# Product-key experts: the three 16-bit parts of the weighted one-hot columns made by GpSimd in one operation instead of by VectorE and GpSimd

## The chip, the cores and the metric

The kernel runs on one core of one Trainium2 chip. The metric is the device time of one execution in microseconds (us). The median of three runs of the kernel before is 5242.01 us (5241.64 to 5245.91).

## The reference, cut to what matters

The program is a chain of eight blocks over 32 images of 113 tokens with 256 features. The change lies in the last block, a product-key expert layer. For every token it scores two sets of 64 keys in 8 heads, keeps the best 8 of each, forms the 64 sums, keeps the best 8 of those, and so has 64 chosen experts of 4096 with a score each. Each expert is one row of a down table and one row of an up table:

```python
xn = _rmsnorm(x, norm_w)
q = (xn @ w_q.T).reshape(b, t, H, 2, DK)
sim1 = jnp.einsum('bthd,hkd->bthk', q[..., 0, :], keys[:, :, 0, :])
sim2 = jnp.einsum('bthd,hkd->bthk', q[..., 1, :], keys[:, :, 1, :])
s1, i1 = jax.lax.top_k(sim1, K)
s2, i2 = jax.lax.top_k(sim2, K)
...
fs, pk = jax.lax.top_k(all_sc, K)
fi = jnp.take_along_axis(all_idx, pk, axis=-1)
...
hidden = jax.nn.gelu(jnp.einsum('btd,bthkd->bthk', xn, wd), approximate=False)
hidden = hidden * jax.nn.relu(fs)
return jnp.einsum('bthk,bthkd->btd', hidden, wu)
```

## The kernel before

The kernel doesn't gather the rows of the tables. It computes all 4096 experts densely for each pair of images and multiplies the activations with a dense matrix of weights that is zero where an expert wasn't chosen. `peer` (L2803) walks over 16 steps of one pair each (226 columns). Every engine has its own program, written out by hand, with semaphores between them.

One step k has two phases. In the phase of the weights, the chosen experts of the step are turned into the dense matrix. A choice has a row code (0 to 127), a column code (0 to 63) and a value. TensorE turns codes and values so that tokens lie along the free axis (`codes_turned`, L2968, into PSUM). The 113 token columns are cut into 15 chunks, 14 of 8 tokens and one of 1. For every chunk:

- VectorE (`one_hot`, L3145) compares a ramp with the row codes into `hot_rows` (L3153, 8 x 128 = 1024 elements in each partition) and with the column codes into `hot_cols` (L3156, 8 x 64 = 512 elements), both bf16.
- The value is kept as a sum of three bf16 parts. The first part times `hot_cols` is made by VectorE (L3160, 512 elements), the second and third by GpSimd in one operation (L3138, 2 x 512 = 1024 elements). All three go into `hot_parts`.
- TensorE (`weights`, L2998) multiplies `hot_rows` with each of the three parts, 24 small matmuls (L3011) that add up in PSUM.
- ScalarE (`evacuate`, L3084) copies the result into `weight`.

`hot_rows`, `hot_cols` and `hot_parts` have three buffers each (HB = 3). So VectorE may write chunk c + 3 only when TensorE has used chunk c (`g_mm`) and GpSimd has read it (`cols_done`); GpSimd may write chunk c + 3 when TensorE has used chunk c. Between the chunks TensorE computes the hidden activations of the step, 8 matmuls for each of 16 blocks (`hidden`, L2994), with ScalarE's GELU behind each (L3090); the order is written out at L3042 to L3049: hidden block i, then weights of chunk i - 3, and the last two chunks after block 15. In the first step all hidden blocks come ahead of the chunks.

The parts themselves are made at the start of a step: ScalarE writes the first part in bf16 (L3076) and the value in f32 (L3077), and copies the first part back to PSUM as `LEAD` (L3079), which is what L3160 reads. GpSimd then makes the second and third part (L3127, L3129, L3131).

In the second phase VectorE scales the input of the next step (L2853, two operations that read two SBUF tensors each), multiplies activations and weights (L3190), and finds the best experts of the next step (`best_experts`, L2888 to L2947). TensorE meanwhile makes the mean of a later pair (L107), the similarities of the next step (L2961, which wait for the last evacuation), the variance (L113), the up projection (L3063, 2 x 64 matmuls) and the first hidden blocks of the next step. VectorE adds the result to the residual (L3198) and goes on with the next step's chunks.

## Time and profile before

| | |
|---|---|
| median of three runs | 5242.01 us |
| the profiled execution, its own time | 5240.93 us |
| its span in the profile | 5239.2 us |
| PE busy | 4548.8 us (87%) |
| DVE busy | 3691.6 us (70%) |
| POOL busy | 2514.7 us (48%) |
| ACT busy | 2143.1 us (41%) |
| the 240 operations of L3138 on POOL | 433.7 us |
| the 240 operations of L3160 on DVE | 686 ns each at 8 tokens |

PE is TensorE, PEld its weight loads, DVE is VectorE, ACT is ScalarE, POOL is GpSimd, SP is SyncE. The shares are averages over all eight blocks of the program, which have different limits. The block of the change fills the last 1200 us; what counts there is read from one step of it. A step can be recognised by the first L3138 of 15; most of the rows below are from the step whose first L3138 starts at 4497.68 us.

### The profile page before, as it was taken

Reading aid. Unit: us, or ns where it says so; the run is one execution under the profiler, and the core shown is the slowest. Engines: PE = TensorE matmul, PEld = TensorE weight load, DVE = VectorE, ACT = ScalarE, POOL = GpSimd, SP = SyncE. Lnnn points to the kernel's source line nnn. Section 1 sums busy time; section 2 is a strip of 40 time slices with the busy share of each in tenths; the row PEclk is TensorE's granted clock in tenths of the full one; section 3 lists DMA queues with packets and bytes.
Section 4 is the critical chain, followed back from the end, with each engine's and each line's share of the span. In section 5 each row is a group of like instructions: output and inputs, shape, how many; then the busy total and the mean of one; then the engine's idle time right before and its main releaser. Section 6 shows DMA issues by size and latency. Waiting matters only on the chain. (4 is left out here: it accounts for less than half of the span.)

```text
span 5239.2 us, 65288 instructions
## 1 busy us (share of the span) xinstructions
PE 4548.8 (87%) x22344; PEld 2895.9 (55%) x22344; DVE 3691.6 (70%) x7355; ACT 2143.1 (41%) x4025; POOL 2514.7 (48%) x1494
## 2 busy tenths in 40 slices
PE   7888899668888888888886998996998999999999
PEld 4555477423333333333333446893445788888888
DVE  3764322479988889888986323215885999999997
ACT  3654111155555555555552223334653233233322
POOL 3442500489999989999994000001221344334433
PEclk8998999889999989999997999997998999999999
DMA  2003133322222222222221000660002000000000
GB/s 72 1 1 112 60 113 114 109 70 68 71 68 70 69 66 68 68 71 69 68 72 38 0 6 1 262 254 25 1 0 85 3 5 5 5 3 5 5 5 5
DMA packets 153112, 287.22 MB, mean 55 GB/s; under 512 B 24441, under 2 KB 135024, under 8 KB 144206
## 3 DMA queue, kind: packets, MB, share of 16 engines
q1 hardware_dynamic: 144926, 263.59, 15.1%
q0 software_dynamic: 6656, 14.04, 0.9%
q10 hardware_dynamic: 1200, 5.42, 0.3%
q8 instruction: 179, 2.93, 0.2%
q14 instruction: 151, 1.24, 0.1%
HBM read 252.33 MB, written 33.42 MB: 55 GB/s over the span
## 5 line engine op out<-in xcount | busy, mean ns | idle before, releaser
L1507 PE MATMUL ssm_ps<-ssm_hc,net_ident 128*128 128x452 f32 x2048 | 959.9, 595 | 192.7 <-DVE ssm_hc L1764 107.8
L1686 POOL TENSOR_TENSOR ssm_dBu<-ssm_du,ssm_bc 128x904 f32<-128x904 f32 x512 | 1065.7, 2105 | 15.2 <-DMA ssm_bc<-ssm_rows 12.9
L1605 ACT ACTIVATE ssm_ps<-ssm_step,ssm_decay 128x448 f32<-128x448 f32 x1024 | 647.5, 636 | 665.2 <-DVE ssm_ps L1754 433.7
L1507 PEld LDWEIGHTS ssm_ps<-ssm_hc,net_ident 128*128 128x128 f32 x2048 | 392.0, 204 | 727.7 <-issue 345.3
L1754 DVE TENSOR_TENSOR_SCAN ssm_ps<-ssm_ps,ssm_dBu 128x452 f32<-128x452 f32 x512 | 564.9, 1103 | 129.5 <-ACT ssm_ps L1605 44.2
L1754 DVE TENSOR_TENSOR_SCAN ssm_hs<-ssm_ps,ssm_dBu 128x452 f32<-128x452 f32 x512 | 551.2, 1076 | 58.5 <-ACT ssm_ps L1605 35.5
L1695 POOL TENSOR_TENSOR ssm_hc<-ssm_hs,ssm_bc 128x904 f32<-128x904 f32 x256 | 538.9, 2105 | 75.2 <-DVE ssm_hs L1754 74.9
L3138 POOL TENSOR_TENSOR peer_hot_parts<-peer_hot_cols,peer_parts 128x1024 bf16<-128x1024 bf16 (+1 forms) x240 | 433.7, 1810 | 127.1 <-DVE peer_hot_cols L3156 114.2
L2994 PE MATMUL peer_ps<-peer_xn,peer_down 128*128 128x226 f32 x2048 | 446.4, 364 | 0.0
L3063 PE MATMUL peer_ps<-peer_hid,peer_up 128*128 128x226 f32 x2048 | 398.3, 355 | 1.6 <-DVE peer_hid L3190 1.6
L3063 PEld LDWEIGHTS peer_ps<-peer_hid,peer_up 128*128 128x128 f32 x2048 | 389.3, 190 | 6.1 <-issue 2.2
L2994 PEld LDWEIGHTS peer_ps<-peer_xn,peer_down 128*128 128x128 f32 x2048 | 376.8, 192 | 3.8 <-issue 0.5
L3090 ACT ACTIVATE peer_hid<-peer_ps 128x452 f32<-128x452 f32 x256 | 140.1, 547 | 440.3 <-PE peer_ps L2994 440.3
L3127 POOL TENSOR_TENSOR peer_rest<-peer_value,peer_parts 128x113 f32<-128x113 f32 x16 | 6.4, 401 | 638.4 <-ACT peer_value L3077 638.4
L1764 DVE TENSOR_TENSOR ssm_hc<-ssm_ps,ssm_bc 128x452 f32<-128x452 f32 x512 | 307.9, 601 | 0.0
L3153 DVE TENSOR_TENSOR peer_hot_rows<-peer_ramp,peer_ps 128x1024 bf16<-128x1024 f32 (+1 forms) x240 | 276.2, 1151 | 16.5 <-ACT peer_ps L3079 16.5
L3011 PE MATMUL peer_ps<-peer_hot_parts,peer_hot_rows 128*128 128x64 bf16 x5424 | 203.1, 196 | 65.4 <-POOL peer_hot_parts L3138 65.2
L3011 PEld LDWEIGHTS peer_ps<-peer_hot_parts,peer_hot_rows 128*128 128x128 bf16 x5424 | 185.3, 100 | 117.7 <-DVE peer_hot_rows L3153 83.5
L2609 POOL TENSOR_TENSOR rw_act<-rw_act 128x452 f32<-128x452 f32 x64 | 78.7, 1239 | 337.6 <-ACT rw_act L2487 337.6
L1557 PE MATMUL ssm_ps<-ssm_ln_out,ssm_w_in 128*128 128x452 f32 x256 | 137.2, 667 | 91.7 <-DVE ssm_conv L1773 91.4
L497 POOL TENSOR_TENSOR at_ex<-at_ex,at_rs 113x452 f32<-113x452 f32 x128 | 120.2, 939 | 198.9 <-DVE at_rs L566 193.4
L3084 ACT ACTIVATE peer_weight<-peer_ps 128x512 f32<-128x512 f32 (+1 forms) x240 | 144.3, 609 | 130.6 <-PE peer_ps L3011 130.3
(425 smaller groups left out, 8051.2 us busy)
## 6 DMA issues: line engine op xcount, KB each, us to landing
ssm_bc<-ssm_rows SPq DMA_DIRECT2D x256, 452.0 KB, 3.6
ex_w<-in_l_ffn_w SPq DMA_DIRECT2D x64, 1024.0 KB, 6.6
moe_w_gu<-in_moe_gate_up SPq DMA_DIRECT2D x16, 704.0 KB
slots_in<-rt_zeros SPq DMA_DIRECT2D x17, 640.0 KB, 8.6
moe_rows_in<-slots_in SPq DMA_DIRECT2D x16, 512.0 KB
slots_out<-xp_rows_out SPq DMA_DIRECT2D x16, 512.0 KB
moe_w_dn<-in_moe_down SPq DMA_DIRECT2D x16, 384.0 KB
peer_down<-in_peer_down_t SPq DMA_DIRECT2D x1, 4096.0 KB, 17.1
```

The lines of the kernel that those rows point to most:

```text
L1507: nc.tensor.matmul(Y_BANK[j][:, 0:GT], c["ident"][:, :], hc[:, q % 2, j, :], start=False, stop=(n == S - 1))\
L1605: nc.scalar.activation(rows(dA(i % 2))[:, :, lo:lo + N - 1], rows(step[hf.d][:, j, :])[:, :, lo:lo + N - 1], ACT.Exp, scale=decay[hf.d][:, ...
L1686: nc.gpsimd.tensor_tensor(dBu[:, q % 2, j:j + 2, :], du[hf.d][:, j:j + 2, :], bc[:, q % RING, 0:1, :].to_broadcast([P, 2, GT]), ALU.mult). ...
L1695: nc.gpsimd.tensor_tensor(hc[:, q % 2, 0:2, :], hs[:, q % 2, :, :], bc[:, q % RING, 1:2, :].to_broadcast([P, 2, GT]), ALU.mult).then_inc(s ...
L1754: nc.vector.tensor_tensor_scan(flow(state, hf.d), flow(dA(i % 2), hf.d), flow(dBu[:, q % 2, j, :], hf.d), 0.0, ALU.mult, ALU.add).then_inc ...
L1764: nc.vector.tensor_tensor(hc[:, q % 2, j, :], HS_BANK[:, 0:GT], bc[:, q % RING, 1, :], ALU.mult)\
L2994: mm = nc.tensor.matmul(ps[1 + i % 3][:, jj * PT:(jj + 1) * PT], down[:, m, i * J + jj, :], xn[:, m, :], start=(m == 0), stop=(m == DK - 1))
L3011: mm = nc.tensor.matmul(ps[4 + ch % HB][:, t * PB * EB:(t + 1) * PB * EB], hot_rows[:, at % HB, t, :], hot_parts[:, at % HB, i, t, :], sta ...
L3063: mm = nc.tensor.matmul(ps[5 + m][:, 0:PT], w_up[:, j, m * P:(m + 1) * P], hid[:, j, :], start=(j == 0), stop=(j == EB - 1))
L3084: nc.scalar.activation(weight[:, :, :, t0:t0 + n], ps[4 + ch % HB][:, 0:n * PB * EB].rearrange("p (t b j) -> p j b t", b=PB, j=EB), ACT.Co ...
L3138: nc.gpsimd.tensor_tensor(hot_parts[:, at % HB, 1:3, 0:n, :], hot_cols[:, at % HB, 0:n, :].unsqueeze(1).to_broadcast([P, 2, n, PB * EB]), ...
L3153: nc.vector.tensor_tensor(hot_rows[:, at % HB, 0:n, :], ramp[:, :].unsqueeze(1).to_broadcast([P, n, P]), codesT[:, 0, t0:t0 + n].unsqueeze ...
```

## The change

- GpSimd's operation at L3138 covers all three parts (3 x 512 = 1536 elements in each partition for 8 tokens) and not only the second and third.
- VectorE's operation at L3160, with its wait for `hot_cols`, goes. So does the semaphore `lead_done`, for which TensorE waited ahead of each chunk and ScalarE ahead of each step; ScalarE waits for `hot_done` instead.
- ScalarE's copy of the first part into PSUM (`LEAD`, L3079) goes. `ct_done` counts two per step, and VectorE's first chunk waits for the second ScalarE copy and no longer for a third.

```diff
-        codesT, LEAD = ps[7][:, 0:2 * N].rearrange("p (a n) -> p a n", n=N), ps[7][:, 3 * N:4 * N]
+        codesT = ps[7][:, 0:2 * N].rearrange("p (a n) -> p a n", n=N)
...
                         pe.wait_ge(s["rows_done"], at + 1)
-                        pe.wait_ge(s["lead_done"], at + 1)
                         pe.wait_ge(s["cols_done"], at + 1)
...
                         if k:
-                            act.wait_ge(s["lead_done"], k * NC)
+                            act.wait_ge(s["hot_done"], k * NC)
                             act.wait_ge(s["cols_done"], k * NC)
                         nc.scalar.activation(parts[:, 0, :], ps[7][:, 2 * N:3 * N], ACT.Copy).then_inc(s["ct_done"], 1)
                         nc.scalar.activation(value[:, :], ps[7][:, 2 * N:3 * N], ACT.Copy).then_inc(s["ct_done"], 1)
-                        act.wait_ge(s["ct_done"], 3 * k + 1)
-                        nc.scalar.activation(LEAD, parts[:, 0, :], ACT.Copy).then_inc(s["ct_done"], 1)
...
-                        pool.wait_ge(s["ct_done"], 3 * k + 2)
+                        pool.wait_ge(s["ct_done"], 2 * k + 2)
...
-                            nc.gpsimd.tensor_tensor(hot_parts[:, at % HB, 1:3, 0:n, :],
-                                                    hot_cols[:, at % HB, 0:n, :].unsqueeze(1).to_broadcast([P, 2, n, PB * EB]),
-                                                    parts[:, 1:3, t0:t0 + n].unsqueeze(3).to_broadcast([P, 2, n, PB * EB]), ALU.mult)\
+                            nc.gpsimd.tensor_tensor(hot_parts[:, at % HB, :, 0:n, :],
+                                                    hot_cols[:, at % HB, 0:n, :].unsqueeze(1).to_broadcast([P, 3, n, PB * EB]),
+                                                    parts[:, :, t0:t0 + n].unsqueeze(3).to_broadcast([P, 3, n, PB * EB]), ALU.mult)\
...
                         if ch == 0:
-                            dve.wait_ge(s["ct_done"], 3 * k + 3)
+                            dve.wait_ge(s["ct_done"], 2 * k + 2)
...
-                        dve.wait_ge(s["hot_done"], at + 1)
-                        nc.vector.tensor_tensor(hot_parts[:, at % HB, 0, 0:n, :], hot_cols[:, at % HB, 0:n, :],
-                                                LEAD[:, t0:t0 + n].unsqueeze(2).to_broadcast([P, n, PB * EB]), ALU.mult)\
-                            .then_inc(s["lead_done"], 1)
```

## Rows read from the trace of the kernel before

**Rows 1.** Page, chain that ended last: shares of the span by engine and line.

```profile
POOL peer_hot_parts L3138 8%; PE peer_ps L3063 8%; PE peer_ps L2961 2%; PE peer_ps L2994 1%; DVE peer_hot_rows L3153 0%; PE peer_ps L107 0%; PE peer_ps L3011 0%; PE peer_ps L113 0%; PE peer_ps L2837 0%; PE peer_ps L3020 0%; DVE peer_idx L2899 0%; ACT peer_parts L3076 0%; POOLq L3137 0%; DVE peer_top L2895 0%; DVE peer_at L2912 0%
```

**Rows 2.** Windows, one step and its chunk phase: stretch, length, busy by engine, PEclk.

```profile
4491.57:4566.53 74.96, 71.53 (x628) 62.80 (x627) 71.83 (x230) 23.66 (x42) 28.19 (x18) 1.00 0.01 4
...
4497.68:4529.47 31.79, 29.96 (x397) 26.03 (x396) 31.35 (x40) 14.40 (x25) 24.71 (x13) 1.00 0.01 2
```

**Rows 3.** Timeline, DVE: start, length, operation, [idle before]; step start and one chunk.

```profile
4495.73 1.22 DVE L3153 TENSOR_TENSOR peer_hot_rows<-peer_ramp,peer_ps 128x1024 bf16<-128x1024 f32 x1 [1.05 <-ACT peer_ps L3079]
...
4500.63 1.21 DVE L3153 TENSOR_TENSOR peer_hot_rows<-peer_ramp,peer_ps 128x1024 bf16<-128x1024 f32 x1
4501.77 0.68 DVE L3156 TENSOR_TENSOR peer_hot_cols<-peer_ramp,peer_ps 128x512 bf16<-128x512 f32 x1
4502.48 0.69 DVE L3160 TENSOR_TENSOR peer_hot_parts<-peer_hot_cols,peer_ps 128x512 bf16<-128x512 bf16 x1
4503.08 1.21 DVE L3153 TENSOR_TENSOR peer_hot_rows<-peer_ramp,peer_ps 128x1024 bf16<-128x1024 f32 x1
```

**Rows 4.** Timeline, POOL, same step: making of the parts, first chunks, last two.

```profile
4495.61 0.40 POOL L3127 TENSOR_TENSOR peer_rest<-peer_value,peer_parts 128x113 f32<-128x113 f32 x1 [38.68 <-ACT peer_value L3077]
...
4497.68 1.90 POOL L3138 TENSOR_TENSOR peer_hot_parts<-peer_hot_cols,peer_parts 128x1024 bf16<-128x1024 bf16 x1 [0.86 <-POOL peer_parts L3131]
4500.07 1.90 POOL L3138 TENSOR_TENSOR peer_hot_parts<-peer_hot_cols,peer_parts 128x1024 bf16<-128x1024 bf16 x1 [0.49 <-DVE peer_hot_cols L3156]
4502.52 1.90 POOL L3138 TENSOR_TENSOR peer_hot_parts<-peer_hot_cols,peer_parts 128x1024 bf16<-128x1024 bf16 x1 [0.55 <-DVE peer_hot_cols L3156]
...
4529.47 2.41 POOL L3138 TENSOR_TENSOR peer_hot_parts<-peer_hot_cols,peer_parts 128x1024 bf16<-128x1024 bf16 x2 [0.55 <-DVE peer_hot_cols L3156]
```

**Rows 5.** Timeline, PE, same step: one chunk and the start of the next.

```profile
4502.23 0.86 PE L3011 MATMUL peer_ps<-peer_hot_parts,peer_hot_rows 128*128 128x64 bf16 x24
4502.93 1.78 PE L2994 MATMUL peer_ps<-peer_xn,peer_down 128*128 128x226 f32 x8
4504.68 0.86 PE L3011 MATMUL peer_ps<-peer_hot_parts,peer_hot_rows 128*128 128x64 bf16 x24
```

**Rows 6.** Chain in order of time, same step: start, length, what.

```profile
4491.57 3.07 PE peer_ps L2994 x16
...
4529.47 1.91 POOL peer_hot_parts L3138
...
4531.63 0.95 PE peer_ps L3011 x27
...
4533.42 7.09 PE peer_ps L2961 x16
```

**Rows 7.** Lines by form, POOL, whole program: form, count, busy us, mean ns.

```profile
L1686 POOL TENSOR_TENSOR ssm_dBu<-ssm_du,ssm_bc 128x904 f32<-128x904 f32 x512 | 1065.7, 2105 | 15.2 <-DMA ssm_bc<-ssm_rows 12.9 <-POOL ssm_du L1702 1.4 <-DVE ssm_hs L1754 1.0
...
L3138 POOL TENSOR_TENSOR peer_hot_parts<-peer_hot_cols,peer_parts 128x1024 bf16<-128x1024 bf16 x224 | 425.7, 1901 | 127.1 <-DVE peer_hot_cols L3156 114.2 <-POOL peer_parts L3131 12.9
L497 POOL TENSOR_TENSOR at_ex<-at_ex,at_rs 113x452 f32<-113x452 f32 x128 | 120.2, 939 | 198.9 <-DVE at_rs L566 193.4 <-PE at_ps L331 5.5
```

**Rows 8.** POOL's one-token chunk: by form in two steps, and last step's timeline.

```profile
L3138 POOL TENSOR_TENSOR peer_hot_parts<-peer_hot_cols,peer_parts 128x128 bf16<-128x128 bf16 x1 | 0.4, 402 | 0.0
...
L3138 POOL TENSOR_TENSOR peer_hot_parts<-peer_hot_cols,peer_parts 128x128 bf16<-128x128 bf16 x1 | 0.6, 552 | 0.0
...
5202.49 2.26 POOL L3138 TENSOR_TENSOR peer_hot_parts<-peer_hot_cols,peer_parts 128x1024 bf16<-128x1024 bf16 x2 [0.55 <-DVE peer_hot_cols L3156]
```

**Rows 9.** Line L2853 (DVE): ns min/median/max, first and last start; then its timeline row.

```profile
L2853 DVE SCALAR_TENSOR_TENSOR peer_xn<-peer_ln_out,peer_nw,peer_ln_rstd x32: 447/589/1008, 3996.2 to 5131.1; 128x226 f32<-128x226 f32 x32
...
4530.62 1.52 DVE L2853 SCALAR_TENSOR_TENSOR peer_xn<-peer_ln_out,peer_nw,peer_ln_rstd 128x226 f32<-128x226 f32 x2
```

**Rows 10.** Windows, TensorE's clock: a later step, and after the last step's chunks.

```profile
4685.00:4760.00 75.00, 71.64 (x627) 64.89 (x626) 71.88 (x230) 23.72 (x43) 28.18 (x18) 0.98 0.01 5
...
5207.00:5215.00 8.00, 7.79 (x33) 7.45 (x34) 8.00 (x16) 0.00 (x0) 0.00 (x0) 0.79 0.00 0
```

More of the change, by code:

```diff
@@ L2827, in peer @@
                  "split_done", "hit_done", "mul_done", "sel_done", "u_done", "bits_done", "code_done", "t_done", "ct_done",
-                 "hid_mm", "gelu_done", "rows_done", "hot_done", "lead_done", "rest_done", "part_done", "cols_done", "g_mm", "evac_done", "wgt_done", "up_mm", "res_done")
+                 "hid_mm", "gelu_done", "rows_done", "hot_done", "rest_done", "part_done", "cols_done", "g_mm", "evac_done", "wgt_done", "up_mm", "res_done")
         s = {x: st.sem(x) for x in names}
```

## The prediction

> **What bounds the kernel now.** I read four views. First the page's chain that ended last, for where the change can count at all: GpSimd's L3138 is the largest entry, beside the up projection L3063 [rows 1]. Second the windows of one step: the step takes 74.96 us, of which VectorE is busy 71.83; in the chunk phase VectorE is busy 31.35 of 31.79 us, TensorE 29.96, and GpSimd only 24.71 [rows 2]. So the chain's name is misleading: it passes through GpSimd because GpSimd's result is the last input of each chunk, but GpSimd waits. Third the timelines, which show the beat. GpSimd starts a chunk every 2.45 us (4500.07, 4502.52), works 1.90 and idles 0.55 until VectorE's `hot_cols` is there [rows 4]. VectorE needs 2.45 us from one `hot_rows` to the next (4500.63 to 4503.08): 1.14 until `hot_cols` starts, 0.71 until L3160, 0.60 until the next chunk [rows 3]. TensorE keeps the same beat (4502.23, 4504.68): 0.70 for the 24 small matmuls, then one hidden block [rows 5], which unhindered takes 3.07/2 = 1.53 us [rows 6]; so TensorE needs 2.23 us of 2.45. The phase is bound by VectorE at 2.45 us a chunk, with TensorE at 2.23 and GpSimd at 1.90 behind it. Fourth, the chain in order of time shows what follows: chunk 13 ends on GpSimd at 4529.47 + 1.91 = 4531.38, TensorE's last chunks start 0.25 us later, and the similarities start at 4533.42, after which TensorE goes on into the next step; in the whole step it is idle 3.4 us [rows 2, 6].
>
> **The change, part by part.**
>
> *VectorE.* L3160 goes: 0.71 + 0.60 us a chunk lie between its neighbours' starts, of which `hot_cols` itself keeps its 0.68 less the overlap of 0.09 that successive operations show (L3160 lasts 0.69 and the next starts after 0.60), 0.59 [rows 3]. VectorE's beat falls from 2.45 to 1.14 + 0.59 = 1.73 us. That is worth nothing by itself if GpSimd now needs more than 2.45.
>
> *GpSimd.* It makes 1536 instead of 1024 elements. No row shows this size, so I take a line through those that there are. 1024 elements take 1901 ns [rows 7], 128 take 402 in the step where nothing else held them up [rows 8]: (1901 - 402)/896 = 1.673 ns an element and 188 ns fixed. A third size checks it: L497, with an operand repeated along the innermost axis as here, takes 939 ns for 452 elements [rows 7], and the line gives 188 + 452 x 1.673 = 944. So 1536 elements take 188 + 2570 = 2758 ns. Operations that don't wait overlap a little: in the last step 1901 + 402 take 2.26 us together, 0.043 less than their sum [rows 8]. The new beat of GpSimd is 2.758 - 0.043 = 2.715 us, which is above VectorE's 1.73 and TensorE's 2.23. GpSimd becomes the bound, 0.265 us a chunk slower than VectorE was.
>
> Bounds for that price: if the 552 ns of the disturbed one-token chunk [rows 8] were the honest one, the slope is 1.506, the operation 2672 and the beat 2.629. If all 1901 ns scaled with the elements, the operation takes 2852 and, with the 0.043 as a gap instead of an overlap the beat is 2.895. I take the line, since the third size lies on it within 5 ns.
>
> *Start of the step.* `LEAD` and VectorE's wait for it go. VectorE starts its first chunk when GpSimd starts L3127, at 4495.61 instead of 4495.73 [rows 3, 4]. GpSimd's first L3138 waits for `hot_cols` and starts 0.13 us earlier (0.12 to 0.13; the making of the parts ends well ahead of it).
>
> *The waits.* TensorE's and ScalarE's wait on `lead_done` cost nothing today: L3160 of a chunk ends some 1.2 us ahead of L3138 of the same chunk (4502.48 + 0.69 against 4502.52 + 1.90) [rows 3, 4]. VectorE now really waits for free buffers: chunk c + 3 waits until GpSimd and TensorE are done with c, queued behind it are the later chunks and L2853, and GpSimd waits for it. With E for the end of GpSimd's chunk c, TensorE is through at about E + 1.1 (0.25 to start, 0.86 of matmuls) [rows 5, 6], VectorE has the new `hot_cols` at E + 1.1 + 1.14 + 0.68 = E + 2.9, and GpSimd asks for it after two more beats, at E + 5.4. The slack of 2.5 us hides it; without it each chunk would pay the missing part.
>
> *The end of the phase.* L2853 reads two SBUF tensors, and its longest time of 1008 ns against 447 lies where it starts during an L3138; the one-token L3138 behind it takes 552 instead of 402 [rows 8, 9]. So the two hold each other up. After the change the same meeting takes place: hidden block 15 ends about E + 2.7 after chunk 11, just as chunk 13 starts on GpSimd, and L2853 waits for its end as now. It ended 0.76 us after chunk 13 (4530.62 + 1.52) [rows 9] and the similarities, which need it, start 2.04 us after it [rows 6]; that covers it. In the first step it could slip in one chunk earlier, for at most 0.5 us once.
>
> The Trainium skill (SBUF — State Buffer, "Who interferes with whom") says that a VectorE instruction with two SBUF inputs excludes a GpSimd instruction that reads SBUF, and that one with at most one SBUF input doesn't contend. The first half is what L2853 shows; by the second, L3160, which reads one SBUF and one PSUM tensor, never held L3138 up, and its going gives GpSimd nothing.
>
> *The sum.* From the first start to the end of chunk 13 the phase took 4531.38 - 4497.68 = 33.70 us [rows 4, 6]. It will take 13 x 2.715 + 2.758 = 38.05. Less the 0.13 of the earlier start, a step is 4.22 us longer. What follows hangs on that end and is as long as before: TensorE's last matmuls, the last evacuation, the similarities, and then TensorE's unbroken work into the next step. All 16 steps have the 15 chunks: 16 x 4.22 = 67.6 us. On the profiled execution, 5240.93 (span 5239.2 plus 1.7), that gives 5308.5; it lies 1.1 below the median of the runs, so the prediction for the median is 5309. By the two bounds of GpSimd's price the step grows by 13 x 2.629 + 2.672 - 33.83 = 3.02 and 13 x 2.895 + 2.852 - 33.83 = 6.66 us, the kernel by 48 and 107: 5290 to 5349.
>
> **The rivals.**
>
> *GpSimd's extra elements cost more than the line.* The f32 operations of the same kind without a repeated innermost operand take 2105 ns for 904 elements [rows 7], with the same fixed 188 ns 2.12 ns an element. If the third part is paid at that price the operation takes 1901 + 512 x 2.12 = 2987 ns and the beat is 2.944: 13 x 2.944 + 2.987 - 33.83 = 7.43 us a step, 119 in all, 5361. For it: it is GpSimd's common price in this program. Against it: L3138 and L497 have the repeated operand, and both lie on 1.673. The Trainium skill (GPSIMD Engine Reference, 3.1 "Elementwise — side-by-side cycle accounting") gives about 2.6 cycles at 1.2 GHz, which is an estimate of 2.17 ns an element and of some 5366 for the kernel; the f32 rows agree with it, L3138 and L497 don't. The same page advises VectorE for elementwise work, which speaks against this change.
>
> *The clock falls at the end of the phase.* TensorE idles longer in each chunk. Behind the last step's chunks, where it had waited for the last evacuation with no similarities to do, it ran at a mean of 0.79 over 8 us; 8 x 0.21 = 1.7 us were lost to the lower of its two levels, 1.2 GHz [rows 10]. If every step lost this ahead of the similarities, 15 x 1.7 = 25 us come on top: 5334. Against it: in four later steps the clock was at 0.98, and 75 us still hold the same 18 operations and 28.18 us of GpSimd as those at 1.00 [rows 2, 10]; the slack in the chunks took it up, and after the change that slack is 0.49 instead of 0.22 us a chunk. The idle time ahead of the last two chunks grows only by about 0.27.
>
> *Faster: L3160 was slowing L3138.* Each of the 14 large L3138 starts 0.04 us behind an L3160 [rows 3, 4], so the rows of this line can't separate the two. If GpSimd stood still for the 0.65 us or so of L3160, 1024 elements truly take 1.25 us and 1536 about 1.74. Then the chunk is bound by TensorE, 2.23: 15 steps gain 13 x 0.22 + 0.13 = 3.0, and the first, where no hidden blocks stand between, 13 x 0.71 + 0.13 = 9.4; 54 us, 5187. It decides from a beat of GpSimd below 2.41, where 14 beats and the 0.043 make 33.83. Against it: L497 has the same price per element with no L3160 near it [rows 7].
>
> *No change:* only with a beat between 2.37 and 2.46, where 16 steps stay within 10 us; no row points there.
>
> **How the numbers follow.** Forecast 0.83, dearer elements 0.06, clock 0.05, faster 0.04, no change 0.02. The range 5290 to 5349 is that of the forecast's own bounds and holds the clock's case; it leaves out the dearer elements, the faster case, no change, and a little of the forecast. About 0.2% (10 us) is what a measurement of this kernel can tell from no change: faster 0.04, same 0.02, slower 0.94.
>
> **What the changed profile would show.** L3138 at 2.76 us for 8 tokens, starts 2.71 apart, almost no idle time in front of it; VectorE idle in the chunk phase, waiting for `cols_done`, with a beat of 2.71 and not 1.73; TensorE waiting about 0.5 us a chunk for GpSimd; the step at 79.2 us. An L3138 above 2.9 or below 2.6 us, a clock below 1.00 at the similarities, or gaps between L3138 operations would make the sum wrong.

## The result and the profile after

The changed kernel takes 5313.42 us (median; 5309.85 to 5315.6), the kernel before, run on the same chip, 5243.56 (5241.64 to 5247.02): a ratio of 1.0132, 95% interval 1.0119 to 1.0146. The forecast was 5309. The profiled execution of the changed kernel took 5314.38 us (span 5312.7), 73.45 more than that of before; the forecast for it was 67.6 more. The medians differ by 69.86, since the profiled execution of before lies 2.6 under its median.

The page comes first, its busy times and its chain that ended last (shares of the span by engine and line):

```profile
PE 4569.5 (86%) x22344; PEld 2904.6 (55%) x22344; DVE 3586.9 (68%) x7115; ACT 2140.2 (40%) x4009; POOL 2698.3 (51%) x1494
...
PE peer_ps L3062 7%; PE peer_ps L2994 7%; PE peer_ps L3010 4%; PE peer_ps L2961 2%; DVE peer_hot_rows L3150 1%; DVE peer_hot_cols L3153 0%; PE peer_ps L107 0%; PE peer_ps L113 0%; PE peer_ps L2837 0%; PE peer_ps L3019 0%; DVE peer_idx L2899 0%; ACT peer_parts L3075 0%; DVE peer_top L2895 0%; DVE peer_at L2912 0%; ACT peer_value L3076 0%
```

It misleads, as in [rows 1], but the other way round. GpSimd stood at the head of the chain when it was not the bound; now it is the bound, and the chain doesn't name it at all. L3138 of before is L3135 here, L3160 is gone, L3011 is L3010 and L3063 is L3062. What bounds the phase has to be read where engines are idle, so the windows follow: two whole steps, and the chunk phase of a third (columns as in [rows 2]: stretch, length, busy time of PE, PEld, DVE, ACT and POOL with their counts, granted clock, then the DMA columns):

```profile
4286.30:4365.29 78.99, 72.81 (x628) 64.39 (x627) 65.31 (x214) 23.50 (x41) 39.74 (x18) 0.98 0.01 4
4126.81:4207.29 80.48, 73.33 (x628) 63.56 (x627) 65.61 (x214) 23.51 (x41) 39.60 (x19) 0.98 0.01 5
4209.20:4247.26 38.06, 32.03 (x411) 28.22 (x409) 26.55 (x29) 15.34 (x26) 38.06 (x15) 0.96 0.01 2
```

In the chunk phase POOL is busy 38.06 of 38.06 us; VectorE, busy 31.35 of 31.79 before [rows 2], now 26.55 of 38.06. A step that took 74.96 [rows 2] takes 79.0, or 80.48. The step lengths can be read off GpSimd's timeline as the distance between the makings of the parts (start, length, operation, idle time before it and its releaser):

```profile
4126.81 0.40 POOL L3124 TENSOR_TENSOR peer_rest<-peer_value,peer_parts 128x113 f32<-128x113 f32 x1 [39.51 <-ACT peer_value L3076]
4207.29 0.40 POOL L3124 TENSOR_TENSOR peer_rest<-peer_value,peer_parts 128x113 f32<-128x113 f32 x1 [40.04 <-ACT peer_value L3076]
4209.20 38.53 POOL L3135 TENSOR_TENSOR peer_hot_parts<-peer_hot_cols,peer_parts 128x1536 bf16<-128x1536 bf16 x15 [0.69 <-POOL peer_parts L3128]
...
4286.30 0.40 POOL L3124 TENSOR_TENSOR peer_rest<-peer_value,peer_parts 128x113 f32<-128x113 f32 x1 [38.57 <-ACT peer_value L3076]
4365.29 0.40 POOL L3124 TENSOR_TENSOR peer_rest<-peer_value,peer_parts 128x113 f32<-128x113 f32 x1 [38.41 <-ACT peer_value L3076]
```

The third line holds the 15 chunks of a step in one unbroken stretch: no idle time is left between GpSimd's operations, where there were 0.55 us a chunk [rows 4]. The lines by form give the price of one (busy us, mean ns of one):

```profile
L3135 POOL TENSOR_TENSOR peer_hot_parts<-peer_hot_cols,peer_parts 128x1536 bf16<-128x1536 bf16 x224 | 609.1, 2760 | 11.1 <-POOL peer_parts L3128 10.4 <-DVE peer_hot_cols L3153 0.7
```

And VectorE's timeline at the end of the phase shows the other side of it:

```profile
4240.11 1.22 DVE L3150 TENSOR_TENSOR peer_hot_rows<-peer_ramp,peer_ps 128x1024 bf16<-128x1024 f32 x1 [0.90 <-PE peer_ps L3010]
4241.25 0.68 DVE L3153 TENSOR_TENSOR peer_hot_cols<-peer_ramp,peer_ps 128x512 bf16<-128x512 f32 x1
...
4244.44 3.90 DVE L2853 SCALAR_TENSOR_TENSOR peer_xn<-peer_ln_out,peer_nw,peer_ln_rstd 128x226 f32<-128x226 f32 x2 [1.19 <-PE peer_ps L2994]
```

VectorE now idles 0.90 us ahead of this `hot_rows`, until TensorE has given a buffer free, and so it is in twelve of the fifteen chunks of a step (165.5 us over 192 waits); it had no idle time there in [rows 3].

**Where the 73.45 us are.** From the first making of the parts (4046.57, before 4044.45) to the end of the span the expert block grew from 1194.75 to 1266.13, by 71.4 us. The other 2.1 lie ahead of it, where nothing was changed: over the ten profiled executions of this document the first making of the parts starts anywhere from 4044.45 to 4053.46. The fifteen step lengths after are 80.24 for the first, then nine plain ones of 78.98 to 79.01 and, among them, four of 80.48 or 80.49, and 77.47 for the last but one; before they are 76.41 for the first, 74.95, and 73.42 for the last but one. So the plain step grew by 4.05, and four steps grew by 1.48 more: 16 x 4.05 + 4 x 1.48 = 70.7; the rest of 0.7 is 0.9 more in the last step and 0.2 less in the first.

### The profile page after: what moved, and what is told of

The parts are those of the page before. It is cut to its first block and busy times, and to the rows that moved or that the text cites. A ratio compares the mean times of both kernels' runs of the same rounds, so it can differ in the third digit from the quotient of the medians.

```text
span 5312.7 us, 64792 instructions
## 1 busy us (share of the span) xinstructions
PE 4569.5 (86%) x22344; PEld 2904.6 (55%) x22344; DVE 3586.9 (68%) x7115; ACT 2140.2 (40%) x4009; POOL 2698.3 (51%) x1494
## 5 line engine op out<-in xcount | busy, mean ns | idle before, releaser
L3135 POOL TENSOR_TENSOR peer_hot_parts<-peer_hot_cols,peer_parts 128x1536 bf16<-128x1536 bf16 (+1 forms) x240 | 617.5, 2614 | 11.1 <-POOL peer_parts L3128 10.4
L3062 PE MATMUL peer_ps<-peer_hid,peer_up 128*128 128x226 f32 x2048 | 398.7, 355 | 1.5 <-DVE peer_hid L3183 1.5
L3150 DVE TENSOR_TENSOR peer_hot_rows<-peer_ramp,peer_ps 128x1024 bf16<-128x1024 f32 (+1 forms) x240 | 277.8, 1158 | 180.9 <-PE peer_ps L3010 165.5
L3062 PEld LDWEIGHTS peer_ps<-peer_hid,peer_up 128*128 128x128 f32 x2048 | 389.6, 190 | 6.2 <-issue 2.2
L3010 PE MATMUL peer_ps<-peer_hot_parts,peer_hot_rows 128*128 128x64 bf16 x5424 | 205.2, 197 | 117.7 <-issue 65.1
L3010 PEld LDWEIGHTS peer_ps<-peer_hot_parts,peer_hot_rows 128*128 128x128 bf16 x5424 | 185.7, 100 | 177.4 <-DVE peer_hot_rows L3150 122.2
```

The lines of the kernel that those rows point to most:

```text
L3010: mm = nc.tensor.matmul(ps[4 + ch % HB][:, t * PB * EB:(t + 1) * PB * EB], hot_rows[:, at % HB, t, :], hot_parts[:, at % HB, i, t, :], sta ...
L3062: mm = nc.tensor.matmul(ps[5 + m][:, 0:PT], w_up[:, j, m * P:(m + 1) * P], hid[:, j, :], start=(j == 0), stop=(j == EB - 1))
L3135: nc.gpsimd.tensor_tensor(hot_parts[:, at % HB, :, 0:n, :], hot_cols[:, at % HB, 0:n, :].unsqueeze(1).to_broadcast([P, 3, n, PB * EB]), pa ...
L3150: nc.vector.tensor_tensor(hot_rows[:, at % HB, 0:n, :], ramp[:, :].unsqueeze(1).to_broadcast([P, n, P]), codesT[:, 0, t0:t0 + n].unsqueeze ...
```

## The experiments

Three things were open. Is GpSimd's price the whole reason, or did L3160 matter to the others? What are the 1.48 us of four steps? And the plain step grew by 4.05 and not by 4.22: what gives 0.17 back? The runs answer them in that order, and the last ones ask what an order of the same work could give that beats both kernels.

| run | median us | ratio to before (95%) | plain step us |
|---|---|---|---|
| before | 5243.56 | 1 | 74.95 |
| the change | 5313.42 | 1.0132 (1.0119 to 1.0146) | 79.00 |
| e1_relief_only | 5177.03 | 0.9872 (0.9856 to 0.9889) | 71.30 |
| e2_gpsimd_three_vector_still | 5318.22 | 1.0143 (1.0126 to 1.0159) | 79.17 |
| e3_lead_from_sbuf | 5252.48 | 1.0016 (1.0005 to 1.0026) | 75.35 |
| e4_shared | 5220.39 | 0.9956 (0.9940 to 0.9973) | 73.25 |
| e5_filled_gap | 5310.05 | 1.0124 (1.0107 to 1.0141) | 79.00 |
| e6_cols_first | 5200.43 | 0.9913 (0.9896 to 0.9930) | 72.22 |
| e7_cols_first_shared | 5177.42 | 0.9871 (0.9855 to 0.9888) | 71.15 |
| e8_third_wait | 5322.41 | 1.0148 (1.0128 to 1.0169) | 79.15 |

The first four of these ran beside the kernel before at 5244.18 us, the last four beside it at 5244.26.

### e1: VectorE's relief alone

The kernel before without L3160 and `LEAD`; GpSimd keeps its two parts, and TensorE takes the unweighted columns as the first.

```diff
-                                                      hot_parts[:, at % HB, i, t, :], start=(i == 0), stop=(i == 2))
+                                                      hot_parts[:, at % HB, i, t, :] if i else hot_cols[:, at % HB, t, :],
+                                                      start=(i == 0), stop=(i == 2))
...
-                        dve.wait_ge(s["hot_done"], at + 1)
-                        nc.vector.tensor_tensor(hot_parts[:, at % HB, 0, 0:n, :], hot_cols[:, at % HB, 0:n, :],
-                                                LEAD[:, t0:t0 + n].unsqueeze(2).to_broadcast([P, n, PB * EB]), ALU.mult)\
-                            .then_inc(s["lead_done"], 1)
```

> The kernel before with VectorE's L3160 and ScalarE's LEAD copy taken out and GpSimd left at two parts; the weights of the first part are left out (TensorE takes hot_cols itself as the first part, so there are still 24 matmuls a chunk). It measures what VectorE's relief is worth where GpSimd pays nothing for it. My theory: L3138 stays at 1.90 us, VectorE needs 1.73 and TensorE 2.23 us a chunk, so the steps 2 to 16 run at TensorE's 2.23 and gain about 2.9 us each, the first runs at GpSimd's 1.86 and gains about 8: 52 us less, 5191. Rival (L3160 was holding L3138 up): L3138 falls from 1.90 to about 1.25 us; the time is about the same, 5187, so L3138's duration decides between them. Rival (VectorE wasn't the bound): no change, 5242.

Measured: 5177.03 us. GpSimd's line by form:

```profile
L3136 POOL TENSOR_TENSOR peer_hot_parts<-peer_hot_cols,peer_parts 128x1024 bf16<-128x1024 bf16 x224 | 423.0, 1903 | 61.6 <-DVE peer_hot_cols L3154 50.0 <-POOL peer_parts L3129 10.4
```

1903 ns with no L3160 anywhere, 1901 with it [rows 7]. L3160 never held GpSimd's operation up, and the rival "faster", which needed 1.25 us here, falls. The Trainium skill (SBUF — State Buffer, "Who interferes with whom") states that a VectorE instruction with at most one SBUF input, outside its modes that use two ports, doesn't contend with GpSimd. These two numbers agree.

The total came out 14 us below the 5191 that was expected of the prediction's theory. The chain in order of time shows why (start, length, what):

```profile
4476.81 0.70 PE peer_ps L3010 x24
4477.51 1.61 PE peer_ps L2994 x8
4479.12 0.70 PE peer_ps L3010 x24
...
4502.26 1.49 PE peer_ps L3010 x51
4503.74 0.85 PE peer_ps L107 x4
```

TensorE is the bound, without a gap, at 0.70 + 1.61 = 2.31 us a chunk and not at 2.23. That alone would have made it worse than expected; but the last three chunks have no hidden block between them and stand in one row of 24 + 24 + 3 = 51 matmuls, 1.49 us in all, and GpSimd starts 0.16 us earlier. A step is 3.65 shorter. The relief of VectorE is thus worth some 67 us as long as no other engine takes the work.

### e2: GpSimd's three parts, and VectorE goes on working

The changed kernel, in which VectorE still makes the product of L3160, into a tensor that nobody reads; `LEAD` and its waits on ScalarE, GpSimd and VectorE are back, but TensorE doesn't wait for VectorE's product.

```diff
+                        dve.wait_ge(s["hot_done"], at + 1)
+                        nc.vector.tensor_tensor(spare[:, 0:n, :], hot_cols[0:N, at % HB, 0:n, :],
+                                                LEAD[0:N, t0:t0 + n].unsqueeze(2).to_broadcast([N, n, PB * EB]), ALU.mult)\
+                            .then_inc(s["lead_done"], 1)
```

> GpSimd makes all three parts as in the changed kernel, but VectorE still does its L3160 as well, into a tile that nobody reads (hit1, f32, 113 partitions), and ScalarE still copies LEAD. My theory: GpSimd's beat of 2.715 us is above VectorE's 2.45, so VectorE's work is hidden and the time is that of the changed kernel, 5307 to 5316, with L3138 at 2.76 us. Rival (L3160 holds L3138 up by some 0.65 us): L3138 at about 3.4 us, 0.65 us a chunk more, 14 x 16 x 0.65 = 146 us on top, about 5455. Rival (the VectorE relief gave something back in the changed kernel): between, 5320 to 5350.

Measured: 5318.22 us, slightly above the expected range. The lines by form of both engines:

```profile
L3160 DVE TENSOR_TENSOR peer_hit<-peer_hot_cols,peer_ps 113x512 f32<-113x512 bf16 x224 | 153.8, 686 | 7.7
...
L3138 POOL TENSOR_TENSOR peer_hot_parts<-peer_hot_cols,peer_parts 128x1536 bf16<-128x1536 bf16 x224 | 609.3, 2762 | 13.6 <-POOL peer_parts L3131 12.8 <-DVE peer_hot_cols L3156 0.9
```

VectorE has its 686 ns back, GpSimd's operation is what it was (2762 against 2760), and the plain step is 79.17 instead of 79.00; about 0.16 of it is the first chunk's later start, since `LEAD` is waited for again. Four steps of 80.64 to 80.66 stand among the plain ones, as in the changed kernel, and here the first and the last but one are longer as well, 82.02 and 79.33 (80.24 and 77.47 there): 1.8 us each, of which more at e8. So with GpSimd at 2.715 us a chunk, taking L3160 off VectorE is worth nothing in the phase; what the plain step grew by is the price of GpSimd's elements.

### e3: L3160 reads its parts from SBUF

The kernel before, without the copy `LEAD`: VectorE's product reads two SBUF tensors.

```diff
                         nc.vector.tensor_tensor(hot_parts[:, at % HB, 0, 0:n, :], hot_cols[:, at % HB, 0:n, :],
-                                                LEAD[:, t0:t0 + n].unsqueeze(2).to_broadcast([P, n, PB * EB]), ALU.mult)\
+                                                parts[:, 0, t0:t0 + n].unsqueeze(2).to_broadcast([P, n, PB * EB]), ALU.mult)\
```

> The kernel before with one thing changed: L3160 reads the first part from SBUF (parts) and not from LEAD in PSUM, and the LEAD copy goes. L3160 then has two SBUF inputs, as L2853 has. My theory: it and L3138 hold each other up as L2853 and the one-token L3138 do: at best L3160 goes first and L3138 starts 0.6 us later, 0.65 + 1.90 = 2.55 us a chunk, 5262; at worst VectorE waits for each L3138, 1.73 + 0.6 + up to 1.3 us, 3.2 us a chunk and over, up to 5410; L3160 or L3138 show it in their durations. Rival (two SBUF inputs don't matter beside GpSimd): 2.45 us a chunk, L3160 at 0.69, and 2.5 us less for the LEAD copy, 5240.

Measured: 5252.48 us, between the two cases, and outside both. The lines by form:

```profile
L3136 POOL TENSOR_TENSOR peer_hot_parts<-peer_hot_cols,peer_parts 128x1024 bf16<-128x1024 bf16 x224 | 538.3, 2403 | 20.9 <-POOL peer_parts L3129 10.4 <-DVE peer_hot_cols L3154 0.7
...
L3158 DVE TENSOR_TENSOR peer_hot_parts<-peer_hot_cols,peer_parts 128x512 bf16<-128x512 bf16 x224 | 154.9, 692 | 7.7
```

GpSimd's operation grew from 1901 to 2403 ns, VectorE's stayed at 692. The two start about 0.1 us apart, VectorE's ahead (4502.97 against 4503.07 in one step), and GpSimd pays: 0.50 us. Its beat is then about that of VectorE, 2.45, and so a step costs only 0.40 more, 75.35. The contention is real, the kernel before keeps out of it by holding the first part in PSUM, and it explains none of the change: GpSimd's 1536 elements lie on the same line as the 1024 that are not disturbed.

### e4: part of the chunks given to GpSimd

If the price per element is the whole story, GpSimd has room for some of the chunks: 0.55 us of idle time in each [rows 4]. Here it makes all three parts in six chunks, VectorE the first part in the other nine.

```diff
+        ALONE = (1, 3, 6, 8, 11, 13)
...
+                            f = 0 if ch in ALONE else 1
+                            nc.gpsimd.tensor_tensor(hot_parts[:, at % HB, f:3, 0:n, :],
...
+                        if ch in ALONE:
+                            return
```

> Both at once: in chunks 1, 3, 6, 8, 11 and 13 of each step GpSimd makes all three parts and VectorE none; in the other nine VectorE makes the first part (L3160) and GpSimd two, as before. My theory of the beats: for 14 chunks GpSimd needs 6 x 2.715 + 8 x 1.858 = 31.2 us, VectorE 14 x 1.73 + 8 x 0.72 = 30.0, TensorE 14 x 2.23 = 31.2, against 34.3 now; with the three buffers to level it out a step is 2 to 3 us shorter, 5195 to 5212. Rival (the buffers don't level out, each chunk pays the slower engine): 6 x 2.715 + 8 x 2.45 = 35.9, 1.6 us a step longer, 5267.

Measured: 5220.39 us, a gain, but 8 us above the upper end of the expected range. The price was right: 2757 ns for each of the 96 operations of 1536 elements, 1901 for each of the 128 of 1024. GpSimd's timeline of a phase shows what was left out:

```profile
4490.62 1.90 POOL L3143 TENSOR_TENSOR peer_hot_parts<-peer_hot_cols,peer_parts 128x1024 bf16<-128x1024 bf16 x1 [0.86 <-POOL peer_parts L3135]
4493.01 22.06 POOL L3143 TENSOR_TENSOR peer_hot_parts<-peer_hot_cols,peer_parts 128x1536 bf16<-128x1536 bf16 x10 [0.50 <-DVE peer_hot_cols L3161]
4515.28 7.84 POOL L3143 TENSOR_TENSOR peer_hot_parts<-peer_hot_cols,peer_parts 128x1536 bf16<-128x1536 bf16 x4 [0.21 <-DVE peer_hot_cols L3161]
```

GpSimd is idle for 0.50 us ahead of chunk 1, whose `hot_cols` stands behind chunk 0's L3160 on VectorE, and for 0.21 later. I had also set the 14 beats of GpSimd against 14 beats of VectorE, 34.3, and not against the 33.70 that the phase took. And in three steps the granted clock fell early in the phase (to a mean of 0.64 to 0.66 over 4 us); these take 73.96 or 73.97 and not 73.25. The order within VectorE matters too, which leads to e6.

### e5: TensorE kept busy at the end of the phase

The changed kernel, with six matmuls ahead of the last two chunks that write unused columns of PSUM.

```diff
                         for ch in range(HU - LAG if k else 0, NC):
+                            if k and ch == HU - LAG:
+                                for i in range(6):
+                                    nc.tensor.matmul(ps[0][:, 256:384], c["ones"][:, :], c["ident"][:, :], start=True, stop=True)
                             weights(k, ch)
```

> The changed kernel with six small f32 matmuls of constants (128 x 128, into unused columns of a PSUM bank) on TensorE ahead of the last two chunks of each step, where it idles 1.85 us in the changed kernel. In the changed kernel's profile the granted clock was at its lower level at the similarities in 4 steps of 15, and those steps take 80.5 us instead of 79.0. Theory (the idle time at the end of the chunk phase lets the clock fall): no step of 80.5 us is left, all are at 79.0, 4 x 1.48 = 6 us less in the profiled execution, about 5308. Rival (the falls come from elsewhere, or the filling delays the last chunks): steps of 80.5 stay or all steps grow by a few tenths of a us, 5313 to 5320.

Measured: 5310.05 us. That can't be told from 5313.42, and the profiled execution took 5313.93, where the rival had put it (5313 to 5320), not 5308. But in it the block began at 4052.82, 6.25 us later than in the changed kernel and behind code that is the same; from there to the end it took 1259.4 us instead of 1266.1. So the steps decide. GpSimd's and TensorE's timelines (the columns as before):

```profile
4370.04 0.40 POOL L3127 TENSOR_TENSOR peer_rest<-peer_value,peer_parts 128x113 f32<-128x113 f32 x1 [38.41 <-ACT peer_value L3079]
4449.04 0.40 POOL L3127 TENSOR_TENSOR peer_rest<-peer_value,peer_parts 128x113 f32<-128x113 f32 x1 [38.41 <-ACT peer_value L3079]
...
4487.08 1.58 PE L3050 MATMUL peer_ps<-net_ident,net_ones 128*128 128x128 f32 x12
4489.10 0.95 PE L3010 MATMUL peer_ps<-peer_hot_parts,peer_hot_rows 128*128 128x64 bf16 x27 [0.44 <-issue]
```

TensorE's idle time ahead of the last chunks is 0.44 us. All steps but the first and the last but one take 78.99 to 79.00; no step of 80.48 is left. In the changed kernel that idle time is 1.85 us, and there the two kinds of step part right behind it. TensorE's timeline, first in the kernel before, then in the changed one a step of 80.48 and one of 79.01:

```profile
4531.63 0.95 PE L3011 MATMUL peer_ps<-peer_hot_parts,peer_hot_rows 128*128 128x64 bf16 x27 [1.59 <-POOL peer_hot_parts L3138]
...
4166.88 0.95 PE L3010 MATMUL peer_ps<-peer_hot_parts,peer_hot_rows 128*128 128x64 bf16 x27 [1.85 <-issue]
4168.89 8.35 PE L2961 MATMUL peer_ps<-peer_kq,peer_xn 128*113 128x512 f32 x16
...
4247.36 0.95 PE L3010 MATMUL peer_ps<-peer_hot_parts,peer_hot_rows 128*128 128x64 bf16 x27 [1.86 <-issue]
4249.15 7.09 PE L2961 MATMUL peer_ps<-peer_kq,peer_xn 128*113 128x512 f32 x16
```

and the windows over the 6 us behind the idle time, with the granted clock third from the end:

```profile
4166.88:4172.88 6.00, 6.00 (x38) 3.46 (x39) 4.74 (x9) 2.66 (x4) 0.37 (x1) 0.72 0.01 3
...
4247.30:4253.30 6.00, 5.94 (x41) 3.34 (x42) 5.15 (x10) 2.66 (x4) 0.43 (x1) 1.00 0.01 3
```

A mean of 0.72 means that for part of these 6 us the lower of the two levels, 1.2 GHz, was granted: 0.28 x 6 = 1.7 us of work at full clock lost, against 1.48 by which the step is longer. So the clock falls after TensorE's idle time at the end of the phase, in four steps of fifteen. In other steps it falls earlier. The windows of the first 11 us of the phase, in the same two steps:

```profile
4128.81:4139.81 11.00, 7.90 (x103) 6.58 (x101) 8.68 (x10) 3.84 (x7) 11.00 (x5) 1.00 0.01 2
...
4209.29:4220.29 11.00, 8.63 (x98) 7.80 (x97) 7.92 (x9) 3.54 (x6) 11.00 (x5) 0.84 0.01 1
```

TensorE idles there too, 2.37 us ahead of a step's first chunk. Of steps 2 to 15 of the changed kernel four have the lower clock at the end of the phase (2, 6, 10 and 14), seven at its start, and three (5, 9 and 13) at neither; in e5 it is none at the end and eight at the start. So the filled gap removed the falls that cost time, not all of them. Why a fall comes in one step and not in the next, with the same idle time, stays open. A lower clock early in the phase costs nothing here: the chunk phase shown first had a mean of 0.96, and its step is a plain one of 79.01, since TensorE has to wait for GpSimd there anyway.

### e6: the columns first

The kernel before; VectorE makes `hot_cols` ahead of `hot_rows`. No work is moved.

```diff
                         if at >= HB:
-                            dve.wait_ge(s["g_mm"], at - HB + 1)
                             dve.wait_ge(s["cols_done"], at - HB + 1)
-                        nc.vector.tensor_tensor(hot_rows[:, at % HB, 0:n, :], ...
                         nc.vector.tensor_tensor(hot_cols[:, at % HB, 0:n, :], ...
+                        if at >= HB:
+                            dve.wait_ge(s["g_mm"], at - HB + 1)
+                        nc.vector.tensor_tensor(hot_rows[:, at % HB, 0:n, :], ...
```

> The kernel before with VectorE's order in a chunk turned round: hot_cols, then hot_rows, then L3160, so that L3160 no longer waits for the operation right in front of it and GpSimd gets hot_cols earlier. Nothing moves to GpSimd. Theory (VectorE bounds the kernel before): its beat falls from 2.45 to 0.59 + 1.14 + 0.60 = 2.33 us, close to TensorE's 2.31; 13 x 0.12 plus up to 0.7 us of an earlier start a step, 25 to 43 us less, 5200 to 5220. Rival (the order doesn't matter since L3160 waits for TensorE's buffers anyway): 5242.

Measured: 5200.43 us, within the expected range. VectorE's timeline over one chunk:

```profile
4425.13 0.69 DVE L3152 TENSOR_TENSOR peer_hot_cols<-peer_ramp,peer_ps 128x512 bf16<-128x512 f32 x1
4425.73 1.22 DVE L3157 TENSOR_TENSOR peer_hot_rows<-peer_ramp,peer_ps 128x1024 bf16<-128x1024 f32 x1
4426.86 0.69 DVE L3161 TENSOR_TENSOR peer_hot_parts<-peer_hot_cols,peer_ps 128x512 bf16<-128x512 bf16 x1
4427.46 0.69 DVE L3152 TENSOR_TENSOR peer_hot_cols<-peer_ramp,peer_ps 128x512 bf16<-128x512 f32 x1
```

From `hot_cols` to the next operation are 0.60 us instead of the 0.71 to L3160, which had to wait for the operation right in front of it [rows 3]; the beat is 4427.46 - 4425.13 = 2.33. And GpSimd has its first `hot_cols` one `hot_rows`, 1.14 us, earlier. The step is 72.22, 2.73 shorter, of which 13 x 0.12 + 1.14 = 2.70 is accounted for; I had allowed up to 0.7 for the earlier start.

### e7: the columns first, and four chunks given to GpSimd

At 2.33 VectorE stands only just above TensorE's 2.31. So e6, and GpSimd makes all three parts in chunks 2, 5, 8 and 11, in which VectorE leaves L3160 out and TensorE doesn't wait for it.

```diff
+        ALONE = (2, 5, 8, 11)
...
-                        pe.wait_ge(s["lead_done"], at + 1)
+                        if ch not in ALONE:
+                            pe.wait_ge(s["lead_done"], leads(k, ch))
```

> e6 and sharing together: hot_cols first, and in chunks 2, 5, 8 and 11 GpSimd makes all three parts and VectorE none. Beats by the rows measured so far: VectorE (10 x 2.33 + 4 x 1.73)/14 = 2.16, GpSimd (4 x 2.715 + 10 x 1.858)/14 = 2.10, TensorE 2.31 as in the run with VectorE's operation taken out. Theory: every chunk phase runs at TensorE's beat and the time comes near that of that run, 5177 to 5190, with the whole computation. Rival (the beats of the two engines don't level out over three buffers): 5195 to 5220, as in the first shared run.

Measured: 5177.42 us (5176.39 to 5180.1), within the expected range, 66.8 under the kernel before and 136 under the changed one, with the whole computation done. A step's window, and TensorE's timeline:

```profile
4403.17:4474.32 71.15, 69.94 (x628) 63.40 (x627) 67.50 (x224) 23.66 (x43) 31.00 (x19) 1.00 0.02 5
...
4416.18 0.86 PE L3016 MATMUL peer_ps<-peer_hot_parts,peer_hot_rows 128*128 128x64 bf16 x24
4416.88 1.78 PE L2998 MATMUL peer_ps<-peer_xn,peer_down 128*128 128x226 f32 x8
```

TensorE is busy 69.94 of 71.15 us: it is the bound, at the total of e1, which left the work out.

### e8: one more wait in front of TensorE's chunk

In the changed kernel TensorE starts a chunk 0.10 us after GpSimd's end (4247.36 against 4247.26); before it was 0.25 [rows 6]. The change took one of its four waits away, `lead_done`, which had long been met; left are `rows_done`, `cols_done` and, behind them, one on the buffer in PSUM (`evac_done` from the fourth chunk on). Here a fourth is put back, on a semaphore that has been met as well. The expectation counts three and two, without the one on PSUM.

```diff
                         pe.wait_ge(s["rows_done"], at + 1)
+                        pe.wait_ge(s["hot_done"], at + 1)
                         pe.wait_ge(s["cols_done"], at + 1)
```

> The changed kernel with one wait put back on TensorE ahead of each chunk, on hot_done, which has always been met long before. In the traces TensorE's first matmul starts 0.25 us behind the end of GpSimd's operation where it had three semaphores to wait for (before, e3, e4) and 0.10 us where it had two (after, e1, e2). Theory (each further wait costs TensorE about 0.15 us behind the last one met): the start is at 0.25 us again and an undisturbed step takes 79.15 us instead of 79.00, 16 x 0.15 = 2.4 us in all. Rival (the 0.15 us have to do with what else runs): 0.10 us, 79.00.

Measured: a plain step of 79.15 us, as expected, 0.15 more. GpSimd's and TensorE's timelines at the start of a phase, and TensorE's of the changed kernel at the same place in the step whose first L3135 starts at 4209.20:

```profile
4526.67 5.47 POOL L3136 TENSOR_TENSOR peer_hot_parts<-peer_hot_cols,peer_parts 128x1536 bf16<-128x1536 bf16 x2 [0.70 <-POOL peer_parts L3129]
...
4529.68 0.86 PE L3011 MATMUL peer_ps<-peer_hot_parts,peer_hot_rows 128*128 128x64 bf16 x24 [2.53 <-POOL peer_hot_parts L3136]
...
4212.05 1.10 PE L3010 MATMUL peer_ps<-peer_hot_parts,peer_hot_rows 128*128 128x64 bf16 x24 [2.37 <-DVE peer_hot_rows L3150]
```

GpSimd's first of the two ends at 4526.67 + 2.757 = 4529.43, TensorE starts 0.25 later; in the changed kernel it ends at 4209.20 + 2.757 = 4211.96, and TensorE starts 0.09 later. In e7 both cases stand in one step: its chunk 0, with four waits, starts 0.26 after GpSimd (4406.61 against 4404.45 + 1.90), its chunk 2, without `lead_done`, 0.10 (4411.56 against 4408.70 + 2.757). Why a met wait that stands ahead of `cols_done` in the program delays the start behind it, no run shows. The total, 5322.41, is longer than 16 x 0.15 says. In the profiled execution (5319.39) that is the clock again: the first step and the last but one take 82.02 and 79.32 instead of 80.24 and 77.47, and TensorE's timeline has the similarities of the latter at

```profile
5204.44 8.79 PE L2961 MATMUL peer_ps<-peer_kq,peer_xn 128*113 128x512 f32 x16 [0.84 <-ACT peer_weight L3082]
```

8.79 us, 7.09 in a plain step. The added wait isn't needed for it: in e2, where TensorE has three waits as in the changed kernel, the same two steps take 82.02 and 79.33. Why the clock cost time in two steps more isn't known.

## Why the prediction was right

**The bound and its price.** The step on which all rests, 1536 elements at 188 + 1536 x 1.673 = 2758 ns, was measured as a median of 2757 and a mean of 2760; the beat is 2.715 us ((29.91 - 2.757)/10 over eleven operations in a row), as forecast. The phase took 38.06 us, forecast 38.05. The line through 128 and 1024 elements held half as far again beyond its end, and e4 has both sizes side by side in one kernel, 1901 and 2757: (2757 - 1901)/512 = 1.672 ns an element. The rival of the dearer elements, 2987 ns, falls. The Trainium skill (GPSIMD Engine Reference, 3.1 "Elementwise — side-by-side cycle accounting") puts `tensor_tensor` at about 2.6 cycles an element, at 1.2 GHz an estimate of 2.17 ns. The measured 1.672 for this operation, with an operand repeated along the innermost axis, speaks against it here.

**The start of the step.** Forecast 0.13 us earlier, measured 0.16: the first L3135 starts 4209.20 - 4207.29 = 1.91 us after the parts are begun, before it was 2.07 [rows 4].

**A term that was missing.** The sum kept 0.25 us between GpSimd's end and TensorE's start. It is 0.10, since TensorE has three waits in front of a chunk and no longer four. With it, 38.06 - 33.70 - 0.16 - 0.15 = 4.05 us a step, which is what the plain step shows, against 4.22 forecast. The prediction costed the wait on `lead_done` at nothing, because L3160 ended long ahead; that wait, though met, cost 0.15 on the path, and so did the one put back in e8. The buffers, too, came free otherwise than it said: VectorE waits not for `cols_done` but for TensorE's use of the buffer (`hot_rows` behind L3010), which cost nothing.

**TensorE's beat.** Read as 2.23 from an undisturbed pair of hidden blocks; it is 2.31, because a block behind the small matmuls takes 1.61 us and not 1.53 (e1). It had no consequence beside GpSimd's 2.715, but the rival "faster" was worked out with it.

**L2853.** The two operations met GpSimd as forecast, but more of it: up to 3541 ns for one, against 1008 before [rows 9]. The line's own row after (ns min/median/max):

```profile
L2853 DVE SCALAR_TENSOR_TENSOR peer_xn<-peer_ln_out,peer_nw,peer_ln_rstd x32: 441/878/3541, 3998.3 to 5199.9; 128x226 f32<-128x226 f32 x32
```

They end at 4244.44 + 3.90 = 4248.34, 1.08 us after GpSimd's chunk 13 and not 0.76. The first of them ends at 4247.98, when GpSimd's last operation of the step (to 4247.73) is over; that fits a GpSimd that no longer pauses between its operations, but no run separates it. The similarities start at 4249.15, so the cover held, with 0.81 us left.

**The clock.** This rival had 0.05 and came true in part: the loss stood at the named place, 1.48 us each, but in four steps of fifteen and not in all, 5.9 us of the 25. The prediction's reason against it, that idle time ahead of the last two chunks grows by only about 0.27 us, was right in itself (1.59 before, 1.85 after) and no protection. The forecast's own 0.17 us a step too much (2.7 us in all), this 5.9, and 2.8 us elsewhere, 2.1 of them ahead of the block, make the 5.9 us between the forecast of the profiled execution, 5308.5, and its 5314.38. That the first has the other sign than the rest is luck: the total is nearer than its terms.

**What did not happen.** VectorE's relief of 0.72 us a chunk, though real, gave nothing, as e2 shows. It is worth 67 us if no other engine gets the work (e1), and the same can be had with the work done, by the order of VectorE's own operations and four of the fifteen chunks shared (e7).

## What to carry to other kernels

Work moved off the engine that bounds a stage makes the stage longer when it is more than the idle time of the engine that takes it: here GpSimd had 0.55 us a chunk and was given 0.86. Before moving whole operations, try the order within the bounding engine (44 us for a swap of two lines, e6) and a split that brings the engines level (e7). For a size that isn't in the trace, a line through two sizes of the same form, checked by a third, was good to a few nanoseconds.

## What the runs showed of the hardware that was not expected

- **A wait that is already met costs time on TensorE.** Four semaphore waits in front of a chunk: 0.25 us from the releaser's end to the start (before and e8); three: 0.10 (after and e2). Why isn't shown.
- **Contention has a side that pays.** VectorE's product with two SBUF inputs, begun about 0.1 us ahead of GpSimd's operation, kept its 692 ns, and GpSimd's grew by 0.50 us (e3). Against a GpSimd that works without pauses, VectorE's L2853 took up to 3541 ns, 441 at the least: there VectorE paid.
- **An operation that waits for the one right in front of it** starts 0.71 us after a `hot_cols` of 0.68; an independent one starts after 0.59 to 0.60 (before, after and e6).
- **TensorE's clock** fell to its lower level at the end of the phase in four of steps 2 to 15, all with 1.85 us of idle time there, and in none where that was 0.44 (e5). At the start of the phase, behind 2.37 us of idle time, it fell in seven and in eight of them; that cost nothing.
